# Queries and keys stacked by way of DRAM, one pass over the context, prologue in a new order

## What was changed

All context keys and values are made in one pass per context pair, for both blocks: `K, ell, g` and `V, ell, g` for block `ell` and pair `g`, the values kept in `v_ctx` for all 8 jobs, the keys in DRAM. The first two pairs come ahead of the first scores, the third and most of the fourth in job 0. Queries are split straight from PSUM without the parity mask; queries and keys are written to DRAM in one DMA each and read back from there into the stacks, six DMAs for the queries and three for a set of keys. The query stack has odd and even heads as its outer dimension, and their zero rows are filled once. GpSimd's fills of the key stack become DMAs; most weights of block 0 are split on GpSimd, not VectorE. In block 0, `mlp_down(j - 2, 2)` moves ahead of the attention.

```diff
 def burst_order():
-    order = [("TI", 0), ("Q", 0), ("K", 0, 0), ("V", 0, 0), ("TI", 1)]
+    order = [("TI", 0), ("K", 0, 0), ("Q", 0), ("V", 0, 0), ("K", 0, 1), ("V", 0, 1), ("K", 1, 0), ("V", 1, 0),
+             ("TI", 1), ("K", 1, 1), ("V", 1, 1)]
...
+        order += [("K", 0, 2)] if j == 0 else []
...
-        order += [("K", j + 1, 0)] if more else []
...
-        order += [("K", j + 1, 1)] if two else []
+        order += [("V", 0, 2), ("K", 1, 2)] if j == 0 else []
+        order += [("K", 1, 3), ("V", 1, 3)] if j == 1 else []
+        order += [("KL", j + 1)] if two else []
...
+        order += [("V", 1, 2)] if j == 0 else []
...
+        order += [("K", 0, 3)] if j == 0 else []
...
-        order += [("V", j + 1, 0)] if two else []
...
+        order += [("V", 0, 3)] if j == 0 else []
...
-        order += [("V", j + 1, sources(j + 1) - 1)] if more else []
+        order += [("VL", j + 1)] if two else []
...
+    key_dram = nc.dram_tensor("key_dram", (JOBS + PAIRS, P, 2, C * T), F32)
+    query_dram = nc.dram_tensor("query_dram", (2, P, 2, C * T), F32)
+    mask_dram = nc.dram_tensor("mask_dram", (2, B * P), F32)
...
-        q_stack = sb("q_stack", [P, 4, 2, C, T], F32R)
+        q_parts = sb("q_parts", [P, 2, C, T], F32R)
+        k_parts = sb("k_parts", [P, 2, 2, C, T], F32R)
+        q_stack = sb("q_stack", [P, 2, 4, C, T], F32R)
...
-        v_ones = sb("v_ones", [P, 2, 2, H, 32])
+        v_ctx = sb("v_ctx", [P, JOBS, 2, H, HD + 1])
+        v_lat = sb("v_lat", [P, 2, H, HD + 1])
...
-            def stack_rows(stack, parts, done):
-
-                for r, part in enumerate(parts):
-                    for p in range(4):
-                        sp.dma_start(stack[32 * r:32 * r + 32, p].bitcast(F32), part[32 * p:32 * p + 32].bitcast(F32)).then_inc(done, 16)
+            def put_keys(*name):
+                n = key_number[name]
+                wait_drained(sp, *name)
+                src = k_parts[:, n % 2].rearrange("p h c n -> p h (c n)")
+                sp.dma_start(key_dram_of(name), src.bitcast(F32)).then_inc(keys_out[n % 2], 16)
+
+            def put_queries(j):
+                wait_drained(sp, "Q", j)
+                src = q_parts[:].rearrange("p h c n -> p h (c n)")
+                sp.dma_start(query_dram[j % 2], src.bitcast(F32)).then_inc(queries_out, 16)
+
+            def stack_keys(slot, name, done):
+
+                wait_keys_out(sp, key_number[name])
+                for r, part in enumerate((0, 0, 1)):
+                    src = key_dram_of(name)[:, part, :].rearrange("(p d) n -> d p n", d=32)
+                    dst = k_stack[32 * r:32 * r + 32, slot].rearrange("d p c n -> d p (c n)")
+                    sp.dma_start(dst.bitcast(F32), src).then_inc(done, 16)
...
-            def stack_queries(j):
-                sp.wait_ge(o_full, 2 * j)
-                sp.wait_ge(q_split, 4 * (j + 1))
-                stack_rows(q_stack, (q_hi, q_lo, q_hi), q_stacked)
+                for r, part in enumerate((0, 1, 0)):
+                    for e in range(2):
+                        src = query_dram[j % 2, :, part, :].rearrange("(p e d) n -> e d p n", e=2, d=HD)[e]
+                        first = 32 * r + HD * e
+                        dst = q_stack[first:first + HD, e].rearrange("d p c n -> d p (c n)")
+                        sp.dma_start(dst.bitcast(F32), src).then_inc(q_stacked, 16)
...
+            load_x(1)
+            put_masks()
+            put_keys("K", 0, 0)
+            put_queries(0)
+            stack_context(0)
+            stack_queries(0)
+            load_ctx(2)
+            put_keys("K", 0, 1)
+            load_ctx(3)
+            put_keys("K", 1, 0)
+            load_weights(5, 8)
+            put_keys("K", 1, 1)
+            stack_context(1)
...
-            def query_parts(j):
-                wait_drained(dve, "Q", j)
...
-                for e in range(2):
-                    nc.vector.tensor_scalar(q_hi[:, e], q_raw[:], vec[:, V_PARITY + e:V_PARITY + e + 1], None, ALU.mult).then_inc(q_split, 1)
-                dve.wait_ge(q_split, 4 * j + 2)
-                for e in range(2):
-                    nc.vector.scalar_tensor_tensor(q_lo[:, e], q_raw[:], vec[:, V_PARITY + e:V_PARITY + e + 1],
-                                                   q_hi[:, e].bitcast(F32), ALU.mult, ALU.subtract).then_inc(q_split, 1)
...
+            def query_lo(j):
+                bank = wait_full(dve, "Q", j)
+                dve.wait_ge(q_hi_done, C * (j + 1))
                 for c in range(C):
...
+                    ins = nc.vector.scalar_tensor_tensor(q_parts[:, 1, c, :], bank[:, c * T:c * T + T], col(layer(j), V_QB, c),
+                                                         q_parts[:, 0, c, :].bitcast(F32), ALU.add, ALU.subtract)
+                    ins.then_inc(drained("Q", j) if c == C - 1 else q_lo_half, 1)
...
-            pool.wait_ge(x_rstd, 1)
-            nc.gpsimd.memset(k_stack[MASK_ROW:MASK_ROW + 2].bitcast(F32), 1.0).then_inc(ones_set, 1)
-            pool.wait_ge(ones_set, 2)
-            nc.gpsimd.memset(k_stack[MASK_ROW:MASK_ROW + 1, 0].bitcast(F32), 0.0).then_inc(ones_set, 1)
-            pool.wait_ge(ones_set, 3)
+            pool.wait_ge(zeros_set, 2)
...
```

More of the change, by code:

```diff
@@ L31 @@
 LAG = 3
[L35 to L38, removed]
+WQ0, WK0, WV0, WO0, WQ1, WK1, WV1, WO1 = 0, 1, 2, 3, 12, 13, 14, 15
+FC, PROJ = ((4, 6, 8, 10), (16, 17, 18, 19)), ((5, 7, 9, 11), (20, 21, 22, 23))
+LOADS = [WK0, WQ0, WV0, WK1, WV1, WO0, 4, 5, 6, 7, 8, 9, 10, 11, WQ1, WO1, 16, 17, 18, 19, 20, 21, 22, 23]
+SPLIT_ON_DVE = 5
+L0_LOADS, FIRST_L1_MLP, LAST_PROJ = 14, 16, 22
+SLOT = {WQ0: 0, WK0: 1, WV0: 2, WO0: 3, WK1: 4, WV1: 5, WQ1: 1, WO1: 2}
+for _ell in range(2):
+    for _i in range(SLICES):
+        SLOT[FC[_ell][_i]], SLOT[PROJ[_ell][_i]] = 6 + _i, 10 + _i
+SLOTS = 14
 V_INW, V_INB, V_QB, V_KB, V_VB, V_NW, V_NB, V_FCB = 0, 2, 4, 6, 8, 10, 12, 14
@@ L53, in sources, with keys_made @@
     return 1 + layer(j)
-def k_bursts_before(j):
-    return sum(sources(i) for i in range(j))
 def latents_before(j):
     return sum(layer(i) for i in range(j))
+def keys_made(n):
+    return C * n
 def ctx_slot(j):
@@ L113, in burst_order, with key_order @@
     return order
+def key_order():
+    return [name for name in burst_order() if name[0] in ("K", "KL")]
 def xattn_kernel(nc, x, ctxT, weights, vectors, rows, ident, mask1, mask2, out):
     number = {name: n for n, name in enumerate(burst_order())}
+    key_number = {name: n for n, name in enumerate(key_order())}
+    load_number = {chunk: n for n, chunk in enumerate(LOADS)}
     exp_number = {}
@@ L255, in wait_hid_used, with wait_keys_out, wait_split, key_dram_of @@
                 eng.wait_ge(hid_used, (SLICES - 1) * j + i + 1)
+        def wait_keys_out(eng, n):
+            eng.wait_ge(keys_out[n % 2], 16 * (n // 2 + 1))
+        def wait_split(eng, chunk):
+            n = load_number[chunk]
+            if n < SPLIT_ON_DVE:
+                eng.wait_ge(w_lo_dve, n + 1)
+            else:
+                eng.wait_ge(w_lo_pool, n + 1 - SPLIT_ON_DVE)
+        def key_dram_of(name):
+            return key_dram[PAIRS * name[1] + name[2] if name[0] == "K" else JOBS + name[1] - PAIRS]
         def col(ell, first, c):
@@ new lines, in load_weights, with load_ctx, put_masks @@
+                    sp.dma_start(w_raw[:, n % W_RING, :], weights[LOADS[n]]).then_inc(w_in[n % W_RING], 16)
+            def load_ctx(g):
+                if g > 1:
+                    sp.wait_ge(ctx_split, g - 1)
+                sp.dma_start(ctx_raw[:, g % 2], ctxT[g]).then_inc(ctx_in[g % 2], 16)
+            def put_masks():
+                sp.wait_ge(masks_set, 4)
+                sp.dma_start(mask_dram.rearrange("l (b n) -> b l n", b=B), mask_bias[:].bitcast(F32)).then_inc(masks_out, 16)
@@ L290, in stack_context @@
             def stack_context(j):
-                slot = ctx_slot(j)
                 if j > 1:
                     sp.wait_ge(o_full, 2 * (j - 1))
-                wait_drained(sp, "K", j, 0)
+                slot, done = ctx_slot(j), ctx_stacked[j % 2]
+                stack_keys(slot, ("K", layer(j), j % PAIRS), done)
+                if j == 0:
+                    sp.wait_ge(masks_out, 16)
+                dst = k_stack[MASK_ROW:MASK_ROW + 1, slot].rearrange("o p c n -> o (p c) n")
+                first = T * (j % PAIRS)
@@ L296, in stack_context, with stack_queries @@
+                src = mask_dram[layer(j):layer(j) + 1, first:first + T].rearrange("o (q n) -> o q n", q=1)
+                sp.dma_start(dst.bitcast(F32), src.to_broadcast([1, 4 * C, T])).then_inc(done, 16)
+            def stack_queries(j):
+                sp.wait_ge(queries_out, 16 * (j + 1))
                 if j > 0:
-                    stack_rows(k_stack[:, slot], (k_hi[:, 0], k_hi[:, 0], k_lo[:, 0]), ctx_stacked)
+                    sp.wait_ge(o_full, 2 * j)
                 else:
-                    for p in range(4):
```

(167 more changed lines are left out.)

327 lines of the change are left out of this document (148 added, 179 removed).

## The computation

```python
# block 0: x (8,128,256) attends to ctx (8,128,256)
q = layer_norm(x, ln1_w, ln1_b) @ q_w + q_b;  k = ctx @ k_w + k_b;  v = ctx @ v_w + v_b
attn = softmax(where(mask1, q k^T * 0.25, -max))
hidden = attn v @ cproj_w + cproj_b + x
x = hidden + gelu(layer_norm(hidden, ln2_w, ln2_b) @ fc_w + fc_b) @ proj_w + proj_b
# block 1: the latents x attend to ctx and to themselves
q = x @ q_w + q_b;  k, v = split(concat([ctx, x]) @ kv_w + kv_b)
attn = softmax(where(mask2 on ctx, q k^T / 16, -inf))
out = rmsnorm(attn v @ out_w + out_b + x, postnorm_w)
out = gelu(out @ mlp_w1 + mlp_b1) @ mlp_w2 + mlp_b2 + x
```

## The kernel as it stood

| what | before |
| --- | --- |
| median of 3 runs | 334.02 us (333.81 to 339.62) |
| the profiled execution: time, span | 334.6 us, 332.6 us |
| TensorE matmul busy, matmuls | 281.6 us (85%), 2640 |
| VectorE, ScalarE, GpSimd busy | 225.2, 186.3, 111.5 us |
| chain that ended last | TensorE 54%, VectorE 18%, issue 8%, ScalarE 8%, SyncE's queue 6%, DMA 4% |
| DMA | 32.33 MB, mean 97 GB/s |

### Profiler output for the unedited kernel

How to read it: one execution, slowest core, us unless ns; L and a number is a source line. 1 busy time by engine, 2 the same in 40 slices (tenths; PEclk the granted TensorE clock), 3 DMA queues, 4 the chain that set the end, 5 groups by cost and what they waited for, 6 DMA issues and landing times.

```text
span 332.6 us, 7002 instructions
## 1 busy us (share of the span) xinstructions
PE 281.6 (85%) x2640; PEld 250.8 (75%) x2640; DVE 225.2 (68%) x425; ACT 186.3 (56%) x355; POOL 111.5 (34%) x135
## 2 busy tenths in 40 slices
PE   0170973698989999999999999999999999999695
PEld 0070941695889889989986998769987799768584
DVE  4989596748647947765894459995798159734632
ACT  3049372436657856773857638786557733683231
POOL 6703020215025624640442404596442402310200
PEclk9997696759999999999999999999999999999999
DMA  6265126612473359258212651238203381000000
GB/s 208 80 212 142 52 61 187 137 32 51 98 168 133 82 117 259 75 125 218 57 36 63 170 118 34 65 99 230 56 1 94 75 218 33 3 33 2 2 32 32
DMA packets 18432, 32.33 MB, mean 97 GB/s; under 512 B 4824, under 2 KB 7520, under 8 KB 18400
## 3 DMA queue, kind: packets, MB, share of 16 engines
q1 hardware_dynamic: 16672, 29.14, 33.6%
q0 software_dynamic: 1728, 2.76, 3.2%
HBM read 10.19 MB, written 1.05 MB: 34 GB/s over the span
## 4 chain that ended last, share of the span: by engine, by line
PE 54%; DVE 18%; issue 8%; ACT 8%; SPq 6%; DMA 4%; POOL 2%; ACTq 0%; DVEq 0%; POOLq 0%
PE bank L379 22%; PE mlp_bank L379 10%; PE o_bank L503 7%; PE bank L469 6%; DVE neg_max L927 5%; PE bank L489 5%; SPq L288 4%; PE bank L416 3%; DVE x_norm L877 3%; ACT probs L731 2%; DVE w_lo L851 1%; PE bank L528 1%; DVE k_lo L913 1%; DMA q_stack<-q_hi 1%; DMA ident_sb<-ident 1%
## 5 line engine op out<-in xcount | busy, mean ns | idle before, releaser
L927 DVE TENSOR_REDUCE neg_max<-bank 128x2 f32<-128x512 f32 (+1 forms) x96 | 60.4, 683 | 16.4 <-PE bank L469 15.8
L751 ACT ACTIVATE gelu_raw<-bank,vec 128x256 f32<-128x256 f32 x64 | 27.0, 473 | 56.4 <-PE bank L379 55.9
L469 PE MATMUL bank<-k_stack,q_stack 97*128 97x128 f32 (+1 forms) x256 | 39.0, 300 | 9.4 <-DMA k_stack<-mask_bias 7.8
L469 PEld LDWEIGHTS bank<-k_stack,q_stack 97*128 97x128 f32 x256 | 35.2, 209 | 10.6 <-DVE q_stack L1024 8.0
L379 PE MATMUL mlp_bank<-w_hi,hid_hi 128*128 128x256 f32 x128 | 37.6, 294 | 3.1 <-DVE hid_lo L995 3.1
L489 PE MATMUL bank<-q_stack,k_stack 98*128 98x256 f32 x192 | 37.4, 307 | 1.8 <-DVE k_lo L913 1.0
L379 PE MATMUL bank<-y_hi,w_hi 128*128 128x256 f32 x128 | 37.4, 292 | 1.4 <-DVE y_lo L891 1.4
L731 ACT ACTIVATE probs<-bank 128x512 f32<-128x512 f32 x64 | 34.6, 613 | 6.1 <-PE bank L489 5.7
L503 PE MATMUL o_bank<-probs,v_ones 128*32 128x128 f32 x768 | 34.9, 282 | 2.8 <-ACT probs L731 2.0
L379 PE MATMUL bank<-y_hi,w_lo 128*128 128x256 f32 x128 | 36.2, 282 | 0.0
L379 PE MATMUL bank<-y_lo,w_hi 128*128 128x256 f32 x128 | 36.2, 282 | 0.0
(11 more groups left out here) (115 smaller groups left out, 723.9 us busy)
## 6 DMA issues: line engine op xcount, KB each, us to landing
q_stack<-q_hi SPq DMA_DIRECT2D x56, 128.0 KB, 3.3
w_raw<-weights SPq DMA_DIRECT2D x24, 256.0 KB, 3.9
k_stack<-k_hi SPq DMA_DIRECT2D x72, 64.0 KB, 2.3
q_stack<-q_lo SPq DMA_DIRECT2D x28, 128.0 KB, 3.5
ctx_raw<-ctxT SPq DMA_DIRECT2D x8, 256.0 KB, 2.8
k_stack<-k_lo SPq DMA_DIRECT2D x32, 64.0 KB
x_sb<-x SPq DMA_DIRECT2D x4, 256.0 KB, 3.0
k_stack<-k_hi POOLq DMA_DIRECT2D x16, 64.0 KB, 2.5
```

The source lines that it names most:

```text
L469: mm = pe.matmul(bank[:, at:at + n * P], q_stack[rows_, p, e, c, cols], k_stack[rows_, slots, p, c, cols], start=True, stop=True)
L751: nc.scalar.activation(gelu_raw[:, i % 2, f, :], bank[:, f * T:f * T + T], ACT.Gelu_apprx_tanh, bias=col(layer(j), V_FCB, 2 * i + f)).then ...
L927: nc.vector.tensor_reduce(neg_max[:, b, first:first + 2 * heads - 1:2], bank[:].rearrange("p (h n) -> p h n", h=heads), AX.X, ALU.max, neg ...
```

## Forecast, written ahead of the run

TensorE, busy nearly without a break from about 75 to 290 us, was taken to set the pace; 14 − 4 + 3 + 6 = 19 us off 334 gives 315, put at 314 us for more clock, 80% within 303 to 324.

## Measured

The edit cost 4.4% of the run time.

| | before | after |
| --- | --- | --- |
| median (all runs) | 333.91 us (330.41 to 339.62) | 347.19 us (346.18 to 349.09) |
| ratio, 95% interval | | 1.0441 (1.0344 to 1.0537) |
| the profiled execution: time, span | 334.6 us, 332.6 us | 347.28 us, 345.4 us |
| TensorE, VectorE, ScalarE, GpSimd busy | 281.6, 225.2, 186.3, 111.5 us | 289.9, 184.4, 181.0, 86.9 us |

The change is slower by 4.4%. The medians are of all runs, while the ratios leave out runs over 1.5% above the fastest of the same kernel, so that a ratio can differ from that of its two medians. VectorE has 41 us less to do and GpSimd 25 us less, and nothing of it arrived in the time.

The account below looks back on a forecast made before the run.

Parts of the forecast that it names:

- the gain that was expected: Jobs 2 to 6: 14 us saved by ten fewer bursts, less 4 us for filler that becomes waiting.
- Bursts taken out of the steady stretch: Jobs 2 to 6: ten fewer bursts of 1.44 us save 14 us where TensorE sets the pace.
- The allowance of 4 us for filler turned to waiting: Steady stretch: 4 us taken off the 14 us saving, because some filler taken out becomes waiting.
- First scores 3 us earlier, with six more bursts before them: Front: first transposes 5 to 6 us earlier, half given back by the queries' DRAM trip; scores 3 us earlier.
- The route I feared most for the other side: All eight jobs: DRAM trips behind SyncE's waits end 3 us late, 24 us, time 339 us; slower by over 2%: 0.05.
- Job 0 6 us shorter: Job 0 from first scores: VectorE loses splits and mask, four more bursts go into TensorE's gaps; 6 us shorter.
- Splits of weights taken off VectorE: Job 0: VectorE loses two sets of weight splits, 1.80 us each, counted within the 6 us.
- A busier TensorE gets more clock: Whole kernel: less time at a granted clock of 0.5 to 0.7, so 314 us instead of 315.

## Looking back

### Why the prediction was wrong

**Main cause.** The splits of the next queries were put where VectorE sets the pace. The changed kernel makes their remainder among the row maxima of the scores, 0.85 us per job between the two transposes of the maxima, where VectorE is busy 7.27 of 7.30 us. The kernel before did it later, while ScalarE's exponentials ran and VectorE had time. With the splits put back behind the maxima, the changed kernel fell from 347.2 to 337.2 us. With the PSUM bank emptied by ScalarE in the same way but the splits left among the maxima, it took 350.8 us. So it is the place in VectorE's queue that costs; freeing the bank alone, which I had first held for the cure, gained nothing in the total.

Of the 13 us by which the change is slower, this one placement is 10.0. In the traces it is 5.8 us in jobs 2 to 6, where it took away more than half of the gain that was expected, and 5.0 us ahead of job 2. The slowdown against the kernel before, 12.6 us in the traces, lies there, in jobs 0 and 1; what else it is made of follows below.

**Bursts taken out of the steady stretch: predicted 14 us less 4, measured 0.** The prediction let ten bursts of twelve matmuls leave the stretch of jobs 2 to 6. The step that failed is the first: TensorE busy without a break was read as TensorE setting the pace. Jobs 2 to 6 took 180.7 us before and 180.9 after, with ten bursts of 1.44 us fewer; TensorE's idle time in them grew from 3.7 to 14.1 us. Five of the bursts, of values, shortened their part from 149.1 to 144.9 us, 4.2 of 7.2 us, nearly all of it in jobs 2 and 3. The other five, of keys, stood in the maxima's part. Before, TensorE (6.97 of 7.20 us) and VectorE (7.12) were both full there, so that taking from one alone gives nothing; and with the query splits added the part grew from 31.7 to 36.0 us. With these splits moved away it was 29.2 us, only 2.5 below the kernel before, with VectorE again busy 6.57 of 6.60 us. The allowance of 4 us for filler turned to waiting was aimed at a DMA of the maxima; that wasn't the limit.

The Trainium skill, Perfetto Trace Analysis, Identifying the Most-Contended Engine, warns of this reading: matmul busy time doesn't tell how near TensorE is to its limit, and the share of the peak rate and the busy time of weight loads are better measures. The traces agree in part: in jobs 2 to 6 of the kernel before, matmul was busy 98% of the time and weight loads 88%, and in the maxima's part 6.97 and 6.15 of 7.20 us. But VectorE's 7.12 is the number that decided.

**First scores 3 us earlier, with six more bursts before them: right, in one trace against one.** They started at 29.2 against 32.8 us, and the first transposes at 7.1 against 14.8 us, 7.7 earlier where 5 to 6 were expected. But with six weight splits moved, an edit behind this point, the first scores came 1.1 us later, and in three kernels with the queries' bank emptied by ScalarE and one and the same front they came at 30.3, 32.8 and 33.0 us: the 3 us are of the size by which this point varies. The queries' trip through DRAM was waited for once, 3.2 us, and never again. With the traffic of the stacks doubled the first scores started 3.6 us later and the kernel took 353.7 us (one run), but no later stack was waited for. The route I feared most for the other side, late DRAM trips in all eight jobs, didn't happen.

**Job 0 6 us shorter: wrong in sign.** From the first scores to job 1's first transpose of the maxima it took 50.9 us against 40.5. The four extra bursts were to go into TensorE's idle time; instead TensorE was busy 6.0 us more and idle 4.4 us more (14.6 against 10.2). The bursts did cover the 4.1 us in which it had waited for the normalised heads. But idle time is filled only where it lies: the last value burst had hidden the norm of the hidden rows and now came earlier in the queue, and the norm itself took longer, so that this wait grew from 2.30 to 5.33 us. New are a wait of 1.8 us for a key split, one of 2.0 us for ScalarE, which makes 1.67 us of weight splits just before, one of 1.7 us for the DMA of the maxima, and one of 1.6 us for the inputs' remainder on GpSimd. The mean granted clock of the piece was low in both, 0.71 and 0.72, so that part of any work put there runs at half the clock, where a burst takes 2.9 us instead of 1.44.

**Splits of weights taken off VectorE: counted as a gain; where they went, six of them cost 3.6 us.** They went to GpSimd, where they stood ahead of the inputs of job 2 and ran beside the norm. The norm's two operations took 2.61 us beside them, where they took 1.77 in the same job of the kernel before and take 0.73 in later jobs:

```profile
68.72 2.61 DVE L1083 TENSOR_SCALAR normed<-h_res,moments,rstd 128x256 f32<-128x256 f32 x2 [0.81 <-POOL rstd L1231]
```

```profile
68.64 3.81 POOL L1248 TENSOR_TENSOR w_lo<-w_raw,w_hi 128x512 fp32r<-128x512 f32 x3
```

(VectorE's and GpSimd's timelines of the changed kernel, start and duration in us.) With six of the splits behind the inputs and the norm, the kernel took 343.6 us, 3.6 less. Whether taking them off VectorE gained anything, no run shows. With both edits, this and the query splits', it took 333.7 us beside 333.6 for the kernel before, ratio 1.0075 (1.0026 to 1.0124): the same within 2%, and if anything a little slower.

**A busier TensorE gets more clock: wrong.** The mean granted clock of the profiled execution went from 0.959 to 0.935. The low stretch after job 0 lasted longer, here in the view by stretches (busy time of TensorE, its weight loads, VectorE, ScalarE, GpSimd, then clock, DMA share, GB/s):

```profile
70.00:80.00 10.00, 7.01 (x32) 6.82 (x33) 4.09 (x6) 4.60 (x10) 7.36 (x6) 0.50 0.19 41
80.00:90.00 10.00, 8.34 (x43) 8.12 (x43) 4.42 (x9) 1.68 (x4) 3.19 (x4) 0.55 0.13 53
```

and with the query splits moved behind the maxima:

```profile
70.00:80.00 10.00, 6.74 (x31) 6.56 (x32) 4.35 (x6) 3.66 (x8) 7.62 (x7) 0.50 0.22 49
80.00:90.00 10.00, 9.30 (x89) 7.97 (x89) 6.15 (x16) 4.96 (x10) 5.86 (x8) 0.89 0.11 44
```

At 0.50 TensorE runs at 1.2 GHz of 2.4. In both traces the clock fell at about 68.5 us, inside the wait of 5.3 us for the norm; it came back at 89.1 us in the first and at 82.1 in the second. Job 1 took 35.1 us in the first kernel and 29.8 in the second. Of the 5.3 us, 1.7 are a wait of TensorE for the query split that only the first has; the rest fits the clock. With the bank emptied by ScalarE and the splits left among the maxima, that wait was gone, but the clock was low for 20.5 us again and job 1 took 33.0 us: so 3.2 us go with the place of the splits and 2.1 with the bank.

The clock is the part of the account that stays open. Ahead of job 2's first maxima transpose TensorE spent 27 us at half the clock in the kernel before, 40 in the changed one, 27 with the query splits moved, 44 with them left among the maxima and the bank freed. So part of what the placements cost, in jobs 0 and 1 above all, came by way of the clock, and no run isolates why it came back earlier in one kernel than in another, when the two traces above are alike from 70 to 80 us. It isn't the whole account: from the first scores to job 1's maxima, where 10.4 of the 12.6 us arose, the mean clock was 0.71 before and 0.72 after. And the 5.8 us in jobs 2 to 6 aren't the clock's, as it was 0.99 there in both; they are VectorE's pace and waits.

**What of the gain was real.** With the two placements mended, in the trace of the fastest of ten executions, the scores of job 0 started 2.4 us earlier than before the change and jobs 2 to 6 were 6.0 us shorter, of 10 expected, but the first scores to job 2 still took 75.0 against 69.9 us. The pass over the context moved work from a part of the kernel that TensorE and VectorE share into jobs 0 and 1, where it cost most of what it saved.

### What to carry to other kernels

Before moving work, ask of the stretch that it leaves and of the one that it enters which engines are full there: where two are, taking from one gives nothing, and a short instruction costs more than a longer one elsewhere if it enters the part in which its engine sets the pace: 0.85 us of query splits per job among the maxima made the kernel 10 us slower than 1.2 us of them behind the maxima, with the bank freed by ScalarE. Filler fills only the gap that it stands in front of in the queue, and a gap that loses its filler opens. When an edit does two things, follow it by one that does a single one of them: here that overturned the explanation.

### What the runs showed of the hardware

An operation of VectorE can take several times its length beside GpSimd: a subtraction of 128x512 from two SBUF inputs 3.36 us against 0.69, and the norm's pair 2.61 us against 0.73. The Trainium skill, SBUF — State Buffer, Who interferes with whom, says that VectorE and GpSimd share a port pair, that a VectorE operation with two SBUF inputs contends with a GpSimd instruction that reads SBUF, and one in a two-port mode with GpSimd at large, and that whichever comes second is blocked until the first is done. The lengths in the traces agree. The order is less plain: by the profile the subtraction started first, at 220.87 us, and its 3.36 us cover three GpSimd operations in a row, from 221.04 to 223.67 us, which is more than one instruction's worth of blocking.
